# Second logits loop of a graph network: gathered rows turned one tile at a time, one relu of 64x512 in place of two of 64x256

## The chip, the cores and the metric

The kernel runs on one core of one Trainium2 chip. The metric is the device time of one execution in microseconds (us); where several executions were timed, their median is given. One execution was taken by the hardware profiler, and all rows below come from that one.

## The reference, cut to what matters

The model is two graph layers over N = 50000 nodes of C = 64 channels and E = 25000 edges, with a residual around each. The first layer holds two GATv2 blocks with H = 4 heads. In the second block, after a graph norm and a relu, the logits of each edge are formed from its source row, its destination row and its 16 edge attributes:

```python
h = jax.nn.relu(_graph_norm(x, batch, gn_weight[i], gn_bias[i], gn_mean_scale[i]))
xl = (h @ Wl).reshape(N, H, C); xr = (h @ Wr).reshape(N, H, C)
ee = (ea @ We).reshape(-1, H, C)
f = jax.nn.leaky_relu(xl[src] + xr[dst] + ee, NEG_SLOPE)
logits = jnp.einsum('ehc,hc->eh', f, att)
```

The edges are sorted by destination. After the two blocks the second layer, an edge network and a node network, follows.

## The kernel before, in words

The edges, padded to 25600, are cut into 200 tiles of 128 edges; four tiles are a chunk (`CT = 4`, `CH = 512` edges), so a pass over the edges has `NCH = 50` chunks. `edge_channels` (`HT`) holds 128 partitions x 25600 columns: the 64 channels of the source in partitions 0 to 63 and the 64 of the destination in 64 to 127. The stages run one behind the other: setup, first logits loop (about 315 to 562 us of the profiled execution), softmax, values, norm, the second logits loop (about 918 to 1202 us), softmax, values, edge network, node network. Between stages the engines meet at a barrier.

Both logits loops are `gat_logits`; `back` is true in the second, which runs over the chunks in reverse. In the second loop GpSimd gathers the source rows of the nodes from HBM with indirect DMAs, one per tile (L893), into a ring of 16 buffers `gs_rows` (`G`, 128 edges x 4 tiles x 64 channels). It is not part of the ring of the compute engines beyond that: it waits for an earlier chunk to land and for a buffer to be turned. Each compute engine then has its order written out by hand. For chunk index i:

- TensorE: `turn(i+2)` transposes the gathered rows into a PSUM bank (L998, two banks in turn); `project_self(i+1)` (L1014) multiplies the destination rows with `wself`; `logits(i-1)` (L1031); `project_edge(i)` (L1022) adds the products of the difference and the edge attributes. An fp32 matmul that is not a transpose stands in the trace as two.
- ScalarE: `hide_source(i+2)` (L1056) applies the norm's scale and bias and the relu to the turned rows and writes them to `edge_channels`; `hide(i+2)` does the same to the destination rows, once into `edge_channels` (L1064) and once into `gl_destination` (L1073); `rectify(i+1)` (two, L1080); `keep(i-1)` (L1087) copies logits out.
- DVE: `differ(i+2)` (L1150) subtracts destination from source; `spread_back(i+3)` (L1141) is a scan over the columns that spreads each destination's row over its edges; `set_apart(i)` (two, L1157) takes the negative part of the leaky relu off.

The semaphores tie these together: `project_self(i+1)` waits until `set_apart(i-1)` has freed its PSUM bank, `set_apart(i)` waits for `project_edge(i)` and stands behind `spread_back(i+3)` on DVE, `differ` waits for `hide` and `hide_source`, and `hide_source` waits for `turn` through `turned`, which the last transpose of a chunk raises by one; `sourced`, raised by the last relu, frees the PSUM bank for the turn two chunks later. SyncE issues the loads of edge attributes and the stores of logits.

In the first loop `turn` is four transposes of 128x128 per chunk (L1006), out of `edge_channels`, in which source and destination rows stand side by side; its two relus read the PSUM bank (L1069, L1073).

Of the kernel before, what the change touches and what calls it, by code (L numbers as in the profile page):

```python
# [20 lines left out]
ACT = mybir.ActivationFunctionType  # L21
AX = mybir.AxisListType.X

N, C, H, DE, E = 50000, 64, 4, 16, 25000
# [3 lines left out]
P = 128  # L28
# [6 lines left out]
TILES, CT = 200, 4  # L35
# [12 lines left out]
AHEAD = 16  # L48
# [848 lines left out]
def gat_logits(nc, block, held, a, m, b, table, fill):  # L897
# [6 lines left out]
    with ExitStack() as ctx:  # L904
# [11 lines left out]
        else:  # L916
# [9 lines left out]
        turned, sourced, hidden, differed, zs, ze, rs, apart, logit, kept, spread, filled, cleared = sems(  # L926
            held, nc, stage, "turned", "sourced", "hidden", "differed", "z_self", "z_edge", "relu_self", "apart", "logits", "kept",
            "spread", "filled", "cleared")
# [8 lines left out]
        def chunk(i, at=slice(0, P)):  # L937
            return HT[at, order[i] * CH:(order[i] + 1) * CH]
# [49 lines left out]
        @block.tensor  # L988
        def _(pe):
            def turn(i):  # L990
                k = i % 2
                if back:
                    pe.wait_ge(landed[k], 16 * CT * (i // 2 + 1))
                    if i >= 2:
                        pe.wait_ge(sourced, i - 1)
                    for j in range(CT // 2):
                        two = G[i % AHEAD][:, 2 * j:2 * j + 2, :].rearrange("p t c -> p (t c)")
                        last = nc.tensor.transpose(turn_bank[k][:, j * P:(j + 1) * P], two, m["ident"][:, :])  # L998
                else:
                    pe.wait_ge(landed[k], GATHERED * (i // 2 + 1))  # L1000
                    pe.wait_ge(joined, i + 1)
                    if i >= 2:
                        pe.wait_ge(hidden, 2 * (i - 1))
                    for j in range(CT):
                        t = i * CT + j
                        last = nc.tensor.transpose(turn_bank[k][:, j * P:(j + 1) * P], HT[:, t * P:(t + 1) * P], m["ident"][:, :])  # L1006
                last.then_inc(turned, 1)

            def project_self(i):
                pe.wait_ge(hidden, 2 * i + 2)  # L1010
                if i >= 2:
                    pe.wait_ge(apart, 2 * (i - 1))
                for f, of in enumerate((HD[i % 2][:, :], chunk(i, slice(C, P)))):
                    nc.tensor.matmul(z_bank[i % 2][f][:, :], m["wself"][f * C:(f + 1) * C, f * P:(f + 1) * P], of,  # L1014
                                     start=True, stop=False, skip_group_check=True).then_inc(zs, 1)

            def project_edge(i):
                pe.wait_ge(differed, i + 1)
                pe.wait_ge(loaded[i % RING], LOADED * (i // RING + 1))
                for f in range(2):  # L1020
                    pe.wait_ge(rs, 2 * i + f + 1)
                    nc.tensor.matmul(z_bank[i % 2][f][:, :], m["wedge"][:, f * P:(f + 1) * P], DA[i % RING][:, :],  # L1022
                                     start=False, stop=True, skip_group_check=True).then_inc(ze, 1)

            def logits(i):
                pe.wait_ge(apart, 2 * i + 2)
                if i >= 2:
                    pe.wait_ge(kept, i - 1)
                for n, (weight, of) in enumerate(((m["att"][:, 0, :], RS[i % 2][:, 0, :]), (m["att"][:, 1, :], RS[i % 2][:, 1, :]),
                                                  (m["linear"][:, :], DA[i % RING][:, :]))):  # L1030
                    last = nc.tensor.matmul(logit_bank[i % 2][n * LANE:(n + 1) * LANE, :], weight, of, start=True, stop=True)  # L1031
                last.then_inc(logit, 1)

            turn(0)
            turn(1)
            project_self(0)
            for i in range(NCH):
                if i + 2 < NCH:
                    turn(i + 2)
                if i + 1 < NCH:  # L1040
                    project_self(i + 1)
                if i:
                    logits(i - 1)
                project_edge(i)
            logits(NCH - 1)

        @block.scalar
        def _(act):
            AB = m["AB"]

            def hide_source(i):
                act.wait_ge(turned, i + 1)
                to = chunk(i, slice(0, C)).rearrange("c (j t p) -> c t j p", j=CT // 2, t=2)
                for t in range(2):
                    r = slice(t * C, (t + 1) * C)
                    last = nc.scalar.activation(to[:, t], turn_bank[i % 2][r, 0:CT // 2 * P].rearrange("c (j p) -> c j p", p=P),  # L1056
                                                ACT.Relu, bias=AB[r, 1:2], scale=AB[r, 0:1])
                last.then_inc(sourced, 1)

            def hide(i):  # L1060
                if back:
                    act.wait_ge(spread, i + 1)
                    of = SC[i % 2]
                    nc.scalar.activation(chunk(i, slice(C, P)), of[C:P, :], ACT.Relu, bias=AB[C:P, 1:2],  # L1064
                                         scale=AB[C:P, 0:1]).then_inc(hidden, 1)
                else:
                    act.wait_ge(turned, i + 1)
                    of = turn_bank[i % 2]
                    nc.scalar.activation(chunk(i), of[:, :], ACT.Relu, bias=AB[:, 1:2], scale=AB[:, 0:1]).then_inc(hidden, 1)  # L1069
                if i >= 2:  # L1070
                    act.wait_ge(differed, i - 1)
                    act.wait_ge(zs, 2 * (i - 1))
                nc.scalar.activation(HD[i % 2][:, :], of[C:P, :], ACT.Relu, bias=AB[C:P, 1:2], scale=AB[C:P, 0:1]).then_inc(hidden, 1)  # L1073

            def rectify(i):
                for f in range(2):
                    act.wait_ge(zs, 2 * i + f + 1)
                    if i >= 2:
                        act.wait_ge(logit, i - 1)
                    nc.scalar.activation(RS[i % 2][:, f, :], z_bank[i % 2][f][:, :], ACT.Relu,  # L1080
                                         bias=m["eem"][:, f:f + 1]).then_inc(rs, 1)

            def keep(i):
                act.wait_ge(logit, i + 1)
                if i >= 2:
                    act.wait_ge(stored[i % 2], 16 * PARTS * (i // 2))
                nc.scalar.activation(LR[i % 2][:, :], logit_bank[i % 2][0:PARTS * LANE, :], ACT.Identity,  # L1087
                                     bias=m["lin0"][:, 0:1]).then_inc(kept, 1)

            def prepare(i):  # L1090
                if back:
                    hide_source(i)
                hide(i)

            def square(i):
                if 0 <= i < NCH:
                    act.wait_ge(rows_landed[i % 2], GATHERED * (i // 2 + 1))
                    if i >= SUMS:
                        act.wait_ge(sum_kept[i % SUMS], 16 * (i // SUMS))
                    nc.scalar.activation(XR[i % SUMS][:, :, :], source_rows(i), ACT.Copy).then_inc(copied, 1)  # L1100
                    act.wait_ge(centred, i + 1)
                    if i >= 2:
                        act.wait_ge(varied, 2 * (i - 1) - 1)
                    nc.scalar.activation(SE[i % 2][:, :, :], CE[i % NORM][:, :, :], ACT.Square).then_inc(squared, 1)

            def root(i):
                if 0 <= i < NCH:
                    act.wait_ge(varied, 2 * i + 2)
                    nc.scalar.activation(RE[i % NORM][:, 3, :], RE[i % NORM][:, 2, :], ACT.Sqrt).then_inc(rooted, 1)

            if not back:
                for i in range(-5, -1):
                    root(i + 4)
                    square(i + 5)
            prepare(0)
            if not back:
                root(3)
                square(4)
            prepare(1)
            rectify(0)  # L1120
            for i in range(NCH):
                if i + 2 < NCH:
                    prepare(i + 2)
                if i + 1 < NCH:
                    rectify(i + 1)
                if not back:
                    root(i + 4)
                    square(i + 5)
                if i:
                    keep(i - 1)  # L1130
            keep(NCH - 1)
# [1070 lines left out]
```

## Time and profile before

| what | value |
|---|---|
| median of 3 runs | 2322.02 us (2318.8 to 2326.11) |
| the profiled execution's own time | 2320.97 us |
| its span, first to last instruction | 2318.9 us |
| mean granted TensorE clock | 0.845 of full speed |
| busy share TensorE / VectorE / ScalarE / GpSimd | 70% / 64% / 37% / 63% |

The span is 2.07 us shorter than the execution's own time. The shares are averages over all stages. The engines are named in rows as PE (TensorE matmul), PEld (TensorE weight load), DVE (VectorE), ACT (ScalarE), POOL (GpSimd), SP (SyncE); L998 is line 998 of the kernel. Starts are counted from the beginning of the span.

### The profile page before, as it was taken

What the parts mean: (1) busy time and instruction counts of PE and PEld (TensorE: products, weight loads), DVE (VectorE), ACT (ScalarE), POOL (GpSimd) and SP (SyncE); (2) the same over time, 40 slices, a digit from 0 to 9 for tenths busy, and PEclk for the clock granted to TensorE, in tenths of its full rate; (3) what the DMA queues carried; (4) which work ended last, traced back from release to release, by engine and by line L of the source; (5) the groups of instructions that cost most, each with busy time, mean ns of one, the idle gap of its engine ahead of it and who ended that gap; (6) DMA issues with size and microseconds to landing.
All of it is one profiled execution on the core that took longest, in us unless ns stands there. A gap on an engine that the chain in (4) does not pass through costs nothing. (4 is left out here: it accounts for less than half of the span.)

```text
span 2318.9 us, 26632 instructions
## 1 busy us (share of the span) xinstructions
PE 1613.7 (70%) x7359; PEld 908.0 (39%) x7359; DVE 1491.4 (64%) x2412; ACT 848.4 (37%) x1466; POOL 1457.1 (63%) x1436
## 2 busy tenths in 40 slices
PE   6618869887299991887854989806777576664345
PEld 6516733332144440222212444404444275653345
DVE  6765578885677673555646655516877576662587
ACT  5403357885000001888850000004545443341025
POOL 7767777772077776777711777757777478777101
PEclk9859989999599995899986999958888877775668
DMA  7826633433255541233322755436666354421667
GB/s 259 275 48 209 230 119 115 118 119 96 63 181 172 153 137 36 79 99 91 98 73 89 223 184 182 138 111 227 236 211 231 98 200 180 176 98 46 287 277 325
DMA packets 199879, 364.64 MB, mean 157 GB/s; under 512 B 60354, under 2 KB 116682, under 8 KB 199614
## 3 DMA queue, kind: packets, MB, share of 16 engines
q1 hardware_dynamic: 130990, 274.49, 34.3%
q0 software_dynamic: 46704, 52.62, 8.7%
q10 hardware_dynamic: 22048, 35.93, 4.6%
q8 instruction: 58, 0.95, 0.2%
q14 instruction: 79, 0.65, 0.1%
HBM read 242.86 MB, written 125.80 MB: 159 GB/s over the span
## 5 line engine op out<-in xcount | busy, mean ns | idle before, releaser
L1520 POOL DMA_INDIRECT table_x<-gv_out,sidx x200 | 194.8, 974 | 163.9 <-ACT gv_out L1502 106.3
L1520 POOL DMA_INDIRECT table_dy<-gv_out,sidx x200 | 194.8, 974 | 158.6 <-DVE gv_out L1452 98.9
L1520 POOL DMA_INDIRECT table_mean<-en_out,sidx x200 | 230.6, 1153 | 94.6 <-issue 59.5
L1774 POOL DMA_INDIRECT en_changes<-table_dy,gidx x200 | 226.3, 1131 | 76.4 <-issue 60.2
L893 POOL DMA_INDIRECT gs_rows<-table_x,gidx x200 | 203.6, 1018 | 72.9 <-issue 60.2
L412 POOL DMA_INDIRECT edge_channels<-in_x,gidx x200 | 205.0, 1025 | 67.5 <-issue 60.2
L412 POOL DMA_INDIRECT edge_channels<-table_x,gidx x200 | 192.1, 960 | 69.2 <-issue 60.7
L1387 PE MATMUL bank<-gv_weighted,wout 128*64 128x512 f32 x400 | 205.7, 639 | 25.8 <-DVE gv_weighted L1428 25.7
L1696 ACT ACTIVATE en_node_hidden<-bank,AB 128x384 f32<-128x384 f32 x66 | 43.9, 665 | 444.2 <-PE bank L1666 442.4
L1022 PE MATMUL bank<-gl_difference,wedge 80*128 80x512 f32 x400 | 200.5, 624 | 0.0
L1014 PE MATMUL bank<-gl_destination,wself 64*128 64x512 f32 x200 | 115.7, 660 | 81.9 <-DVE gl_self L1157 75.8
L1157 DVE SCALAR_TENSOR_TENSOR gl_self<-bank,gl_self 128x512 f32<-128x512 f32 x200 | 134.2, 689 | 47.5 <-PE bank L1022 43.7
L1080 ACT ACTIVATE gl_self<-bank,eem 128x512 f32<-128x512 f32 x200 | 126.6, 684 | 81.4 <-PE bank L1031 78.5
L1428 DVE TENSOR_TENSOR gv_weighted<-bank,gv_alpha 128x1024 f32<-128x1024 f32 x100 | 121.2, 1212 | 30.6 <-DMA gv_last<-last_row 13.9
L1370 PE MATMUL bank<-edge_channels,wdiff 128*128 128x512 f32 x200 | 113.7, 654 | 31.1 <-ACTq L208 31.1
L1445 DVE TENSOR_TENSOR_SCAN edge_channels<-gv_goes_on,edge_channels,bank 64x512 f32<-64x512 bf16 x98 | 124.1, 1267 | 16.5 <-PE bank L1387 16.3
L1150 DVE TENSOR_TENSOR gl_difference<-edge_channels,gl_destination 64x512 f32<-64x512 f32 x100 | 68.2, 682 | 101.5 <-ACT gl_destination L1073 53.3
L1653 PE MATMUL bank<-wmean,en_node_hidden 128*128 128x128 f32 x390 | 97.0, 337 | 46.6 <-DVE en_node_sum L1737 45.8
L1022 PEld LDWEIGHTS bank<-gl_difference,wedge 80*128 80x128 f32 x400 | 68.5, 191 | 136.8 <-issue 133.5
L1014 PE MATMUL bank<-edge_channels,wself 64*128 64x512 f32 x200 | 118.7, 675 | 0.0
L1502 ACT ACTIVATE gv_out<-bank 128x256 f32<-128x256 f32 x50 | 19.2, 384 | 270.7 <-DMA table_x<-gv_out,sidx 208.9
L1031 PE MATMUL bank<-gl_self,att 128*32 128x512 f32 x400 | 109.3, 626 | 3.4 <-DVE gl_self L1157 3.4
(289 smaller groups left out, 3852.2 us busy)
## 6 DMA issues: line engine op xcount, KB each, us to landing
gv_alpha<-alpha_row SPq DMA_DIRECT2D x400, 128.0 KB
h_channels<-in_xT SPq DMA_DIRECT2D x13, 960.0 KB, 7.8
table_x<-h_centred SPq DMA_DIRECT2D x13, 960.0 KB, 4.8
gb_rows<-table_x ACTq DMA_DIRECT2D x13, 960.0 KB, 6.3
table_x<-gb_next ACTq DMA_DIRECT2D x13, 960.0 KB, 8.3
en_node_sum<-in_x SPq DMA_DIRECT2D x13, 960.0 KB
en_node_change<-table_dy SPq DMA_DIRECT2D x13, 960.0 KB
en_node_first<-table_x SPq DMA_DIRECT2D x13, 960.0 KB
```

What stands on the lines that cost most here:

```text
L412: pool.indirect_dma_start(m["HT"][:, at:at + C], None, table[:, :], bass.IndirectOffsetOnAxis(ap=m["gidx"][:, t, side:side + 1], axis=0)). ...
L893: pool.indirect_dma_start(m["G"][i % AHEAD][:, j, :], None, m["T"][1][:, :], bass.IndirectOffsetOnAxis(ap=m["gidx"][:, t, 0:1], axis=0)).t ...
L1014: nc.tensor.matmul(z_bank[i % 2][f][:, :], m["wself"][f * C:(f + 1) * C, f * P:(f + 1) * P], of, start=True, stop=False, skip_group_check= ...
L1022: nc.tensor.matmul(z_bank[i % 2][f][:, :], m["wedge"][:, f * P:(f + 1) * P], DA[i % RING][:, :], start=False, stop=True, skip_group_check= ...
L1080: nc.scalar.activation(RS[i % 2][:, f, :], z_bank[i % 2][f][:, :], ACT.Relu, bias=m["eem"][:, f:f + 1]).then_inc(rs, 1)
L1157: nc.vector.scalar_tensor_tensor(RS[i % 2][:, f, :], z_bank[i % 2][f][:, :], 0.0, RS[i % 2][:, f, :], ALU.max, ALU.subtract).then_inc(apar ...
L1370: nc.tensor.matmul(diff_bank[c % 2][:, :], m["wdiff"][:, :], HT[:, c * CH:(c + 1) * CH], start=True, stop=True).then_inc(apart, 1)
L1387: last = nc.tensor.matmul(unit_bank[c % 2][0:C, :], m["wout"][:, f, :], V[c % 2][:, f, :], start=f == 0, stop=f == 1)
L1428: nc.vector.tensor_tensor(V[c % 2][:, :, :], diff_bank[c % 2][:, :].unsqueeze(1).to_broadcast([P, 2, CH]), AL[c % RING][:, :, :], ALU.mult ...
L1445: nc.vector.tensor_tensor_scan(HT[0:C, first:first + CH], CB[c % RING][0:C, :], unit_bank[c % 2][0:C, :], HT[0:C, first - 1:first] if c el ...
L1520: pool.indirect_dma_start(table[:, :], bass.IndirectOffsetOnAxis(ap=m["sidx"][:, t:t + 1], axis=0), OE[k][:, j, :], None, bounds_check=N - ...
L1774: pool.indirect_dma_start(G[p % RING][:, j, :], None, m["DY"][:, :], bass.IndirectOffsetOnAxis(ap=m["gidx"][:, t, 0:1], axis=0)).then_inc( ...
```

## The change

In the second loop, `turn` makes four transposes of one tile each (128 edges x 64 channels into 64 partitions x 128 columns) in place of two transposes of two tiles side by side (128 x 128). The turned rows of a chunk then lie in partitions 0 to 63 of the whole bank, 512 columns in the order of the edges, and `hide_source` is one activation of 64x512 in place of two of 64x256 that each took one half of the partitions and wrote every second run of 128 columns. The first loop is not touched.

```diff
                     if i >= 2:
                         pe.wait_ge(sourced, i - 1)
-                    for j in range(CT // 2):
-                        two = G[i % AHEAD][:, 2 * j:2 * j + 2, :].rearrange("p t c -> p (t c)")
-                        last = nc.tensor.transpose(turn_bank[k][:, j * P:(j + 1) * P], two, m["ident"][:, :])
+                    for j in range(CT):
+                        last = nc.tensor.transpose(turn_bank[k][0:C, j * P:(j + 1) * P], G[i % AHEAD][:, j, :], m["ident"][:, :])
...
             def hide_source(i):
                 act.wait_ge(turned, i + 1)
-                to = chunk(i, slice(0, C)).rearrange("c (j t p) -> c t j p", j=CT // 2, t=2)
-                for t in range(2):
-                    r = slice(t * C, (t + 1) * C)
-                    last = nc.scalar.activation(to[:, t], turn_bank[i % 2][r, 0:CT // 2 * P].rearrange("c (j p) -> c j p", p=P),
-                                                ACT.Relu, bias=AB[r, 1:2], scale=AB[r, 0:1])
-                last.then_inc(sourced, 1)
+                nc.scalar.activation(chunk(i, slice(0, C)), turn_bank[i % 2][0:C, :], ACT.Relu, bias=AB[0:C, 1:2],
+                                     scale=AB[0:C, 0:1]).then_inc(sourced, 1)
```

## Rows read from the trace of the kernel before

**Rows 1.** Waits, 934 to 1187 us: waiter <- releaser: us in total, times, longest us

```profile
PE bank L1014 <- DVE gl_self L1157: 49.4, 47, 1.4
...
DVE gl_difference L1150 <- ACT gl_destination L1073: 42.7, 25, 2.3
...
ACT edge_channels L1056 <- PE bank L998: 11.5, 47, 1.0
```

**Rows 2.** Timeline of two chunks: start us, us, engine, line, operation [idle before <- releaser]

```profile
1045.67 0.66 PE L1014 MATMUL bank<-gl_destination,wself 64*128 64x512 f32 x1 [1.37 <-DVE gl_self L1157]
...
1047.72 1.99 PE L1022 MATMUL bank<-gl_difference,wedge 80*128 80x512 f32 x4
...
1049.06 0.68 ACT L1087 ACTIVATE gl_logits_row<-bank,lin 96x512 f32<-96x512 f32 x1
1049.21 1.29 DVE L1157 SCALAR_TENSOR_TENSOR gl_self<-bank,gl_self 128x512 f32<-128x512 f32 x2
1049.54 0.38 PE L998 MATMUL bank<-ident,gs_rows 128*128 128x128 f32 x2
1049.96 1.14 ACT L1056 ACTIVATE edge_channels<-bank,AB 64x256 f32<-64x256 f32 x2 [0.22 <-PE bank L998]
1050.65 0.66 PE L1014 MATMUL bank<-gl_destination,wself 64*128 64x512 f32 x1 [0.72 <-DVE gl_self L1157]
...
1051.12 0.81 ACT L1064 ACTIVATE edge_channels<-gl_spread,AB 64x512 f32<-64x512 f32 x1
...
1051.96 0.81 ACT L1073 ACTIVATE gl_destination<-gl_spread,AB 64x512 f32<-64x512 f32 x1
...
1052.80 0.69 DVE L1150 TENSOR_TENSOR gl_difference<-edge_channels,gl_destination 64x512 f32<-64x512 f32 x1 [2.30 <-PE bank L1031]
...
1053.52 1.28 DVE L1141 TENSOR_TENSOR_SCAN gl_spread<-gl_goes_back,gl_spread,edge_channels 64x512 f32<-64x512 bf16 x1
...
1054.84 1.29 DVE L1157 SCALAR_TENSOR_TENSOR gl_self<-bank,gl_self 128x512 f32<-128x512 f32 x2
...
1056.27 0.66 PE L1014 MATMUL bank<-gl_destination,wself 64*128 64x512 f32 x1 [1.37 <-DVE gl_self L1157]
```

**Rows 3.** Windows: stretch, length, busy PE, PEld, DVE, ACT, POOL, PEclk, DMA, GB/s

```profile
330.00:545.00 215.00, 193.25 (x777) 71.75 (x776) 187.47 (x476) 172.12 (x346) 157.36 (x164) 1.00 0.41 116
...
917.00:938.00 21.00, 13.20 (x30) 4.38 (x30) 10.36 (x12) 13.36 (x20) 16.12 (x17) 0.50 0.28 72
...
979.00:982.50 3.50, 3.50 (x11) 0.41 (x11) 1.97 (x2) 1.30 (x2) 2.59 (x4) 0.53 0.44 127
```

**Rows 4.** Timeline of TensorE: starts of project_self, second loop

```profile
934.83 1.19 PE L1014 MATMUL bank<-gl_destination,wself 64*128 64x512 f32 x1 [1.20 <-DVE gl_self L1157]
...
1142.66 0.84 PE L1014 MATMUL bank<-gl_destination,wself 64*128 64x512 f32 x1 [1.37 <-DVE gl_self L1157]
...
1149.24 0.67 PE L1014 MATMUL bank<-gl_destination,wself 64*128 64x512 f32 x1 [0.72 <-DVE gl_self L1157]
...
1186.63 0.66 PE L1014 MATMUL bank<-gl_destination,wself 64*128 64x512 f32 x1 [1.36 <-DVE gl_self L1157]
```

**Rows 5.** Timeline of TensorE in the first logits loop

```profile
426.07 0.60 PE L1006 MATMUL bank<-ident,edge_channels 128*128 128x128 f32 x4
427.18 0.66 PE L1014 MATMUL bank<-gl_destination,wself 64*128 64x512 f32 x1 [0.51 <-DVE gl_self L1157]
```

**Rows 6.** Single lines, duration ns min/median/max: edge network's turn; gl_destination in both loops

```profile
L1858 PEld LDWEIGHTS bank<-ident,en_centred x200: 108/112/178, 1567.7 to 1840.6; 128*64 128x64 f32 x100
L1858 PE MATMUL bank<-ident,en_centred x200: 272/273/423, 1567.7 to 1840.8; 128*64 128x128 f32 x100
...
L1073 ACT ACTIVATE gl_destination<-bank,AB x50: 774/775/777, 317.3 to 557.0; 64x512 f32<-64x512 f32 x50
```

**Rows 7.** The tile gs_rows: gathers and turns (first and last start), landing

```profile
L893 POOL DMA_INDIRECT gs_rows<-table_x,gidx x200: 943/947/1884, 905.4 to 1171.3; - x100
...
L998 PE MATMUL bank<-ident,gs_rows x100: 270/274/476, 917.9 to 1185.0; 128*128 128x128 f32 x100
...
DMA to landing us min/median/max: 2.3/2.7/4.5
```

## Prediction, made before the change was run

> **What bounds the kernel now.** The change lies in the second logits loop alone, so I read that loop and not the shares of the page. First the waits of the stretch in which it runs steadily: TensorE waits 47 times, once per chunk, for DVE before it projects a destination; ScalarE waits 47 times for the turn of the gathered rows, 0.24 us each; half of DVE's waits for its difference end with ScalarE's `gl_destination` [rows 1]. So three engines wait in a ring and none of them is full.
>
> Then the timeline of two chunks, which shows the ring [rows 2]. Call the start of `project_self` S. From S = 1045.67: logits, then edge products at 1047.72 (1.99 long), the two transposes of the turn at 1049.54 (0.38), ScalarE's two relus on them at 1049.96 (1.14), its relu of the destination rows at 1051.12 and that of `gl_destination` at 1051.96, DVE's difference at 1052.80, its scan at 1053.52, its pair of `set_apart` at 1054.84, and behind that the S after next, 1056.27. Each step starts within 0.2 us of the end of the one before. This is ring C: 10.60 us, and it sets S two chunks on.
>
> A second, shorter ring sets the next S: 1045.67, edge products end at 1049.71, the second half of `set_apart` ends at 1050.50, S = 1050.65. That is ring E, 4.98 us, and no relu and no turn lies in it. In the loop steps of 4.98 and 5.62 us therefore alternate, and TensorE idles 0.72 and 1.37 us before S [rows 2]. What ring C loses, the long step loses, until it too is 4.98.
>
> Third, the granted clock by stretch [rows 3]. The loop starts at the lower level of 1.2 GHz (0.50 until 938 us), then has 2.4 GHz but for four falls of 3.4 us, of which the first is shown (the others at 1033.7, 1088.2 and 1142.8). Each follows one of the 1.37 us idles. In a fall a step of 4.98 takes 6.58 us: S goes from 1142.66 to 1149.24 [rows 4], so a fall costs 1.60. The first logits loop, where the same wait leaves 0.51 us idle, has clock 1.00 from 330 to 545 us in all its steps [rows 3, 5].
>
> The count closes: from S = 934.83 to S = 1186.63 are 251.80 us [rows 4]; 23 passes of ring C make 243.8, four falls 6.4, which leaves 1.6 for the first pass at half clock.
>
> **The change, part by part.**
>
> *Turn.* Two 128x128 transposes become four of 64 columns each. In the first loop four 128x128 take 0.60 us from the first start to the last end [rows 5]. The edge network has transposes of exactly the new form (128x64 weights): one takes 273 ns, its weight load 112 ns [rows 6], so loads one behind the other would give 3 x 0.112 + 0.273 = 0.61, the same. Two take 0.38 [rows 2]. So the turn ends 0.22 later. TensorE has room for it: it idles at least 0.72 behind the turn. At half clock I take it doubled, 0.44.
>
> *Relu.* Two of 64x256 (1.16 us from the start of the first to the next instruction [rows 2]) become one of 64x512. The trace has the same form, a PSUM source with pointer scale and bias, in the first loop's `gl_destination`: 775 ns [rows 6]. With the 0.02 us from one ScalarE instruction to the next that is 0.795, so 0.365 is saved. Bounds: 0.70 by ScalarE's 96x512 `keep`, which reads PSUM with a bias alone (0.68), and 0.84 by the 64x512 relus from SBUF (0.81 and the gap behind) [rows 2], that is 0.46 to 0.32 saved. I take 0.365, from the row of the same form.
>
> The Trainium skill ("ScalarE: Activation LUTs", What ACT_TABLE_LOAD costs) gives 186 ns + 0.833 ns per column, some 93 ns for each pointer operand, and 93 ns of overlap between neighbours. That makes 585 and 799 ns, near the 775 of the row; but by its overlap the pair would take 1.08 where the timeline has 1.14, and the saving would shrink to 0.28, the whole sum to 1.3 us. The pair in the trace shows no overlap, and the trace decides.
>
> *Sum on ring C.* -0.365 + 0.22 = -0.145 us per pass (bounds -0.24 and -0.10), so 10.455 us per two chunks, steps of 4.98 and 5.475. Ring E contains neither edit, and two of its steps (9.96) stay below ring C. Times 23 passes: 3.3 us (2.3 to 5.5). ScalarE is free when the longer turn ends: its `keep` ends at 1049.74, the turn then ends at 1050.14 [rows 2]. The first pass, at half clock, is nearly even: 0.44 against 0.365.
>
> *Clock falls.* The idle before the long S shrinks by both terms: 1.37 - 0.145 - 0.22 = 1.00 us; the short one to 0.50. At 1.37 four of 23 idles were followed by a fall, at 0.51 in the first loop none was. 1.00 lies between; by proportion 4 x (1.00 - 0.51) / (1.37 - 0.51) = 2.3 falls would stay. I take two, an estimate: two less are 3.2 us.
>
> *No floor in the way.* The last gather is issued at 1171.3, takes 0.95 and lands 2.7 later, at 1175.0; its turn now starts at 1185.0 by its second transpose, 1184.9 by the first [rows 7]. The loop could come 9.9 us earlier before it waited for rows. No DMA, no queue and no semaphore is moved: the turn still gives one increment per chunk and the relu one. The next stage starts when the loop ends, so a gain passes on.
>
> **Sum.** 3.3 + 3.2 = 6.5 us off the profiled execution's own 2320.97, that is 2314.5. The median of the runs shown is 1.05 above that execution; with it I forecast 2315.5.
>
> **Rivals.**
>
> 1. *All four falls stay.* Gain 3.3, time 2318.7. For it: the idle stays long, and from the end of the edge products to the long S hardly anything changes (5.62 - 4.04 = 1.58 us before, 1.44 after [rows 2]), as what leaves the idle is mostly filled by transposes. The Trainium skill ("TensorE: Matmul & The Clock Gate", Part 4) says that a transpose doesn't count as a busy TensorE in the way a matmul does. By that rule the falls would stay. The trace neither shows nor refutes it: in the first loop the stretch from the end of the edge products (0.17 after the turn's start, as here) to S is 0.94 us, and the clock holds [rows 2, 5].
>
> 2. *All four falls go.* 3.3 + 6.4 = 9.7 us, just short of the 9.9 at which the gathers would bound it; time 2312.3. For it: the clean first loop with the same four-transpose turn. Against: 1.00 us is still twice its idle.
>
> 3. *Relu and turn cancel.* If the single relu saves only the 0.22 that the turn costs (it would have to take 0.94 us), the time stays 2322. Against: the 512-column relus shown take 0.78 to 0.81 us [rows 2, 6].
>
> 4. *More falls, slower.* A loop of 10.455 instead of 10.60 us meets the clock's changes elsewhere, and more of its 23 long idles could be followed by one. Each costs 1.60, so from the third further fall (3.3 / 1.60 = 2.1) the change loses; a fall after every second long idle, 12 in place of 4, gives 12.8 - 3.3 = 9.5 us more, 2331.5. Against: the idle gets shorter, not longer.
>
> **How the numbers follow.** 0.3% is 7 us, about what a measurement of this kernel can tell from no change. Chances: forecast 0.44, rival 1 0.25, rival 2 0.18, rival 3 0.06, rival 4 0.07. The forecast's gain of 6.5 stands right below the bound; as medians of three scatter by some us (the runs go from 2318.8 to 2326.11), I count nearly half of it as faster (0.20), the rest as the same. Of rival 1 0.03 is faster, 0.22 same; of rival 2 0.15 and 0.03; rival 3 is the same; of rival 4 0.05 is slower, 0.02 same. Together faster 0.38, same 0.57, slower 0.05. The range: at the low end rival 2 with the better bound of the sum, cut by the gathers at 9.9 us and with 3 us of scatter, 2309; at the high end rival 3 and one more fall's scatter, 2323.5. Only rival 4 and odd scatter lie outside.
>
> **What would show it.** Steps of 4.98 and about 5.47 us between the starts of `project_self`; four transposes in 0.60 us; one relu of 64x512 at about 775 ns; 1.00 and 0.50 us of idle before S; two falls of the clock between 938 and 1190 us; the loop's last S some 6 us earlier against its first. The prediction is wrong if the relu is followed by the destination relu later than 0.83 us after its start, if the four transposes of 64 columns come further apart than 0.11 us, if a matmul of the turn waits for a gather, or if the number of falls is not between one and three.

## The result and the profile after

| what | before | changed |
|---|---|---|
| median of 11 runs | 2322.02 us (2313.84 to 2333.64) | 2311.33 us (2304.61 to 2316.91) |
| the profiled execution's own time | 2320.97 us | 2311.03 us |
| its span | 2318.9 us | 2309.1 us |

The ratio is 0.9954, 95% interval [0.994, 0.9968]: 7.4 to 13.9 us faster, 10.7 by the medians. The gain is larger than the 6.5 us forecast, and the time lies inside the range; of the cases it is rival 2, no falls of the clock.

The timeline of two chunks of the changed kernel answers to [rows 2] (line 1013 is `project_self`, 1021 the edge products, 997 the turn, 1052 the one relu, 1059, 1068, 1145, 1136 and 1152 the steps behind it):

```profile
1047.95 0.66 PE L1013 MATMUL bank<-gl_destination,wself 64*128 64x512 f32 x1 [0.51 <-DVE gl_self L1152]
...
1049.99 1.98 PE L1021 MATMUL bank<-gl_difference,wedge 80*128 80x512 f32 x4
...
1051.82 0.60 PE L997 MATMUL bank<-ident,gs_rows 128*64 128x128 f32 x4
...
1052.46 0.77 ACT L1052 ACTIVATE edge_channels<-bank,AB 64x512 f32<-64x512 f32 x1 [0.44 <-PE bank L997]
1053.26 0.81 ACT L1059 ACTIVATE edge_channels<-gl_spread,AB 64x512 f32<-64x512 f32 x1
1053.41 0.66 PE L1013 MATMUL bank<-gl_destination,wself 64*128 64x512 f32 x1 [1.00 <-DVE gl_self L1152]
...
1054.09 0.81 ACT L1068 ACTIVATE gl_destination<-gl_spread,AB 64x512 f32<-64x512 f32 x1
...
1054.93 0.68 DVE L1145 TENSOR_TENSOR gl_difference<-edge_channels,gl_destination 64x512 f32<-64x512 f32 x1 [1.66 <-ACT gl_destination L1068]
...
1055.64 1.28 DVE L1136 TENSOR_TENSOR_SCAN gl_spread<-gl_goes_back,gl_spread,edge_channels 64x512 f32<-64x512 bf16 x1
...
1056.96 1.29 DVE L1152 SCALAR_TENSOR_TENSOR gl_self<-bank,gl_self 128x512 f32<-128x512 f32 x2
...
1058.39 0.66 PE L1013 MATMUL bank<-gl_destination,wself 64*128 64x512 f32 x1 [0.51 <-DVE gl_self L1152]
```

Ring C is the same chain of steps, now 1058.39 - 1047.95 = 10.44 us. The turn takes 0.60 where it took 0.38, the relu 0.80 to the next instruction where the pair took 1.16. The long step is 5.46, the short one 4.98, and the idles ahead of S are 1.00 and 0.51, as worked out.

The waits of 934 to 1180 us answer to [rows 1]: TensorE waits 14 us less in all, and ScalarE waits longer for each turn (22.8 / 47 = 0.49 us, before 0.24), since the turn ends later and its own work is shorter.

```profile
PE bank L1013 <- DVE gl_self L1152: 35.2, 47, 1.0
...
ACT edge_channels L1052 <- PE bank L997: 22.8, 47, 1.7
```

The windows answer to [rows 3]. The clock is at its lower level until 941.5 us, where it was 938 before, and then does not fall once:

```profile
917.00:941.50 24.50, 17.25 (x41) 6.26 (x42) 10.86 (x12) 13.54 (x19) 18.71 (x20) 0.50 0.30 65
941.50:1190.00 248.50, 212.03 (x852) 75.40 (x851) 151.36 (x187) 196.47 (x281) 173.28 (x173) 1.00 0.36 96
```

The starts of `project_self` close the count, as [rows 4] did before: the first step behind the low clock takes 7.57 us, and from 943.44 to the last S at 1183.79 are 240.35 us, 23 passes of 10.45, with nothing left over for falls.

```profile
935.87 1.19 PE L1013 MATMUL bank<-gl_destination,wself 64*128 64x512 f32 x1 [0.51 <-DVE gl_self L1152]
...
943.44 0.66 PE L1013 MATMUL bank<-gl_destination,wself 64*128 64x512 f32 x1 [0.51 <-DVE gl_self L1152]
```

Across the loop, from the third S to the last, the two profiles differ by 256.78 - 247.92 = 8.9 us; the rest of the 9.8 us between the spans lies outside it, 1.0 us more ahead of the third S and 2.0 us less behind the last.

### The profile page after: what moved, and what is told of

Read it like the earlier page. It is cut to its first block and busy times, and to the rows that moved or that the text cites. A ratio compares the mean times of both kernels' runs of the same rounds, so it can differ in the third digit from the quotient of the medians.

```text
span 2309.1 us, 26782 instructions
## 1 busy us (share of the span) xinstructions
PE 1615.4 (70%) x7459; PEld 913.8 (40%) x7459; DVE 1491.6 (65%) x2412; ACT 829.9 (36%) x1416; POOL 1448.5 (63%) x1436
```

## The experiments

The theory: ring C lost 0.365 us of relu and gained 0.22 of turn, 23 times; and the falls of the clock went because TensorE idles less ahead of S (theory I). Against the first half stands that the turn is hidden and the relu did it all. Against the second stand two others: that only stretches without products (matmuls that are not transposes) count, by which transposes would not help (theory II), and that the falls hang on how the loop's period meets the clock (theory III).

### The same two kernels again

No edit; each was profiled a second time.

> The kernel before, unchanged, profiled once more. If the four falls belong to the loop (to its long idle of 1.37 us at a period of 10.60 us), there are four again, five passes of ring C apart, with steps of 6.58 us. If they came from that one execution, their number and places differ.

> The changed kernel, unchanged, profiled once more. If the missing falls belong to the loop, all steps behind the start are again 4.98 and 5.47 us and no fall is seen. If not, one to four falls. The clock's rise at the start may come some us earlier or later, as the first profile has it 3 us later than the kernel before.

Measured: the kernel before 1.0012 [0.9996, 1.0028] against itself, the changed one 0.9935 [0.9912, 0.9957] against the kernel before. The windows of the kernel before have two falls this time, not four:

```profile
942.00:1022.00 80.00, 63.80 (x240) 21.62 (x240) 49.09 (x61) 69.41 (x107) 61.46 (x60) 1.00 0.33 98
1022.00:1026.00 4.00, 3.55 (x10) 0.71 (x10) 2.27 (x3) 1.89 (x3) 3.04 (x4) 0.57 0.39 119
1026.00:1171.00 145.00, 117.06 (x441) 39.88 (x438) 88.16 (x108) 125.27 (x192) 109.88 (x108) 1.00 0.33 97
1171.50:1176.00 4.50, 3.52 (x10) 0.56 (x10) 2.80 (x4) 2.40 (x4) 0.27 (x1) 0.63 0.20 71
```

The changed kernel has none again:

```profile
941.50:1190.00 248.50, 212.59 (x852) 75.47 (x846) 152.16 (x189) 197.95 (x282) 175.86 (x175) 1.00 0.33 95
```

So falls come again in this loop (a step of 6.63 us, behind an idle of 1.35), but their number and their places are those of one execution. From the third S to the last the second pair takes 254.60 and 246.80 us; over both pairs the loop gains 8.3 us on average, of which ring C is 23 x 0.15 = 3.5, and the falls, four less in one pair and two in the other, are 3 x 1.6 = 4.8. The steps at the start, while the clock is low, scatter by about a microsecond between executions of one kernel, with no side to it.

### The turn alone

The changed kernel, with the relu split in two again:

```diff
-                nc.scalar.activation(chunk(i, slice(0, C)), turn_bank[i % 2][0:C, :], ACT.Relu, bias=AB[0:C, 1:2],
-                                     scale=AB[0:C, 0:1]).then_inc(sourced, 1)
+                for t in range(2):
+                    w = slice(t * CH // 2, (t + 1) * CH // 2)
+                    last = nc.scalar.activation(chunk(i, slice(0, C))[:, w], turn_bank[i % 2][0:C, w], ACT.Relu, bias=AB[0:C, 1:2],
+                                                scale=AB[0:C, 0:1])
+                last.then_inc(sourced, 1)
```

> The turn alone: four transposes of 64 columns, and still two relus of 64x256, now of the two halves of the columns. By my sum only the turn's 0.22 us enters ring C: 10.82 us per two chunks, steps of 4.98 and 5.84, idles before S of 0.50 and 1.37. 23 passes cost 5.1 us. If the clock falls with the length of TensorE's idle (theory I), the long idle is 1.37 as in the kernel before and about four falls stay: about 2327, 0.2% slower than before. If only the stretch without products counts (theory II), that is 1.80 us and there are four falls or more: 2327 or slower. If the falls hang on how the loop's period meets the clock's own rhythm (theory III), their number is open. Rival to the sum: if the turn is hidden and all of the gain came from the relu, ring C stays 10.60 and the time 2322.

Measured: 2318.06 us, ratio 0.9975 [0.9954, 0.9997]. Faster than before, where 2327 was expected. One reason stands in the timeline: the pair of relus takes 1.01 us, not 1.14.

```profile
1054.43 1.01 ACT L1054 ACTIVATE edge_channels<-bank,AB 64x256 f32<-64x256 f32 x2 [0.44 <-PE bank L997]
1055.47 0.81 ACT L1062 ACTIVATE edge_channels<-gl_spread,AB 64x512 f32<-64x512 f32 x1
1055.63 0.66 PE L1013 MATMUL bank<-gl_destination,wself 64*128 64x512 f32 x1 [1.24 <-DVE gl_self L1155]
```

Ring C is 10.69 us here (steps of 4.98 and 5.71): 10.60 + 0.22 - 0.12 = 10.70. The turn is not hidden. The other reason is the clock: behind the start it doesn't fall, with 1.24 us of idle, where four falls were expected.

```profile
951.00:1193.00 242.00, 202.99 (x814) 72.50 (x813) 146.46 (x181) 202.47 (x318) 172.36 (x167) 1.00 0.33 94
```

The profile alone doesn't show a gain: at the start the clock rose at 930.5 us and was low again from 937 to 951, and from the third S to the last are 255.7 us, where the two profiles of the kernel before have 256.8 and 254.6. That this kernel is faster rests on the timed ratio.

### The pair of relus on one half of the partitions

The kernel before, with another source for the second relu:

```diff
-                    last = nc.scalar.activation(to[:, t], turn_bank[i % 2][r, 0:CT // 2 * P].rearrange("c (j p) -> c j p", p=P),
-                                                ACT.Relu, bias=AB[r, 1:2], scale=AB[r, 0:1])
+                    last = nc.scalar.activation(to[:, t], turn_bank[i % 2][0:C, 0:CT // 2 * P].rearrange("c (j p) -> c j p", p=P),
+                                                ACT.Relu, bias=AB[0:C, 1:2], scale=AB[0:C, 0:1])
```

> The kernel before, whose second relu reads partitions 0 to 63 of the bank again instead of 64 to 127: every second tile gets the rows of its neighbour. In the run with the turn alone the pair of relus took 1.01 us, in the kernel before 1.14. If it is the other half of the partitions that keeps the second relu from starting before the first has ended, the pair takes 1.01 to 1.04 here, ring C is about 10.48 and the kernel is 2 to 3 us faster. If it is the output written in every second run of 128 columns, the pair stays at 1.14 and ring C at 10.60.

Measured: 2309.72 us, ratio 0.996 [0.994, 0.998]. The output is still written in every second run of 128 columns, and the pair takes 1.01:

```profile
1051.36 1.01 ACT L1056 ACTIVATE edge_channels<-bank,AB 64x256 f32<-64x256 f32 x2 [0.22 <-PE bank L998]
1052.40 0.81 ACT L1064 ACTIVATE edge_channels<-gl_spread,AB 64x512 f32<-64x512 f32 x1
```

So it is the second relu's reading of the other 64 partitions (bank, scale and bias) that kept it from overlapping the first. Whether the step from one half to the other costs the overlap, or that the second read partitions 64 to 127 and wrote 0 to 63, is not separated. Nor is reading the same partitions always enough: the two relus of the destination rows both read 64 to 127, write different halves, and start 0.84 us apart at 0.81 us each [rows 2]; why is not shown. Ring C is 10.47 (4.98 and 5.49), 3 us less in 23 passes; this profile has one fall, at an idle of 1.23:

```profile
1062.50:1067.00 4.50, 3.98 (x11) 0.91 (x12) 2.34 (x3) 2.04 (x4) 3.47 (x4) 0.62 0.42 113
```

### The relu alone

The changed kernel, with two transposes of 128x128 in its turn again:

```diff
-                    for j in range(CT):
-                        last = nc.tensor.transpose(turn_bank[k][0:C, j * P:(j + 1) * P], G[i % AHEAD][:, j, :], m["ident"][:, :])
+                    for j in range(CT if i < 2 else CT // 2):
+                        two = G[i % AHEAD][:, 2 * (j % 2):2 * (j % 2) + 2, :].rearrange("p t c -> p (t c)")
+                        last = nc.tensor.transpose(turn_bank[k][:, j * P:(j + 1) * P], two, m["ident"][:, :])
```

> The relu alone: two transposes of 128x128 as before and one relu of 64x512 over the whole bank; half of the columns it reads are then old rows of an earlier chunk, so half of the source rows in this loop are not the right ones. By my sum ring C loses the relu's 0.365 alone: 10.235 us, steps of 4.98 and 5.25, idles 0.72 and 1.00; 23 passes give 8.4 us. Theories I and II: no falls (idle 1.00, stretch 1.21), 6.4 more, less some 1 us at the start: 13 to 14 us faster than before, 2308 to 2309, unless the gathers bound the end of the loop. Theory III: the number of falls is open, each 1.6. Rival to the sum: if the turn's 0.22 was hidden, this kernel runs like the changed one, 2311, with ring C at 10.45.

Measured: 2308.07 us, ratio 0.9923 [0.9895, 0.9951], as the sum has it. The timeline shows 10.235 almost to the digit (steps of 4.98 and 5.25), with a turn of 0.38 and an idle of 1.00; the window has no fall.

```profile
1102.24 0.38 PE L998 MATMUL bank<-ident,gs_rows 128*128 128x128 f32 x2
1103.62 0.66 PE L1014 MATMUL bank<-gl_destination,wself 64*128 64x512 f32 x1 [1.00 <-DVE gl_self L1153]
...
1108.61 0.66 PE L1014 MATMUL bank<-gl_destination,wself 64*128 64x512 f32 x1 [0.73 <-DVE gl_self L1153]
```

```profile
942.00:1180.00 238.00, 197.59 (x743) 66.93 (x740) 149.95 (x186) 196.10 (x279) 170.39 (x174) 1.00 0.34 98
```

With the two runs before it, both terms of ring C, the turn's and the relu's, are shown one by one.

### The idle filled, with transposes and with products

The kernel before, with work behind the turn that nothing reads; in the second run the four transposes are two fp32 products of the identity.

```diff
                 last.then_inc(turned, 1)
+                if back:
+                    if i:
+                        pe.wait_ge(sourced, i)
+                    for j in range(4):
+                        nc.tensor.transpose(turn_bank[1 - k][:, (2 + j % 2) * P:(3 + j % 2) * P], m["ident"][:, :], m["ident"][:, :])
```

> The kernel before, with four more transposes of the identity (128x128) behind each turn, after the turn's increment, into the unused half of the other turn bank: TensorE is busier by 0.43 to 0.45 us where it idles, and neither ring gets longer: ring C 10.60, idles 0.28 and 0.93. Theory I (idle of any kind): the four falls go, 6 us faster than before, 2316. Theory II (a transpose does not count): the stretch without products stays 1.58, four falls, 2322. Theory III (the loop's period decides): the period is the same, four falls, 2322.

> The kernel before, with two more products of the identity (128x128, fp32, two passes each, about 0.43 us in all) in the same place. Ring C 10.60, idles 0.28 and 0.93. Theories I and II: the four falls go, 6 us faster than before, 2316. Theory III: four falls, 2322. With the run before: both fast is theory I, only this one fast is theory II, neither is theory III.

Measured: 2313.52 us, ratio 0.9966 [0.9946, 0.9987], and 2315.06 us, 0.997 [0.9952, 0.9987]. More work, and both are faster. With the transposes:

```profile
1054.28 0.38 PE L998 MATMUL bank<-ident,gs_rows 128*128 128x128 f32 x2
1054.50 0.60 PE L1012 MATMUL bank<-ident 128*128 128x128 f32 x4
1056.02 0.66 PE L1019 MATMUL bank<-gl_destination,wself 64*128 64x512 f32 x1 [0.92 <-DVE gl_self L1162]
...
1061.00 0.66 PE L1019 MATMUL bank<-gl_destination,wself 64*128 64x512 f32 x1 [0.29 <-DVE gl_self L1162]
```

```profile
951.50:1190.00 238.50, 211.46 (x903) 84.53 (x900) 145.65 (x179) 205.41 (x315) 170.62 (x167) 1.00 0.33 95
```

With the products:

```profile
1054.23 0.61 PE L1012 MATMUL bank<-ident 128*128 128x128 f32 x4
1055.77 0.66 PE L1020 MATMUL bank<-gl_destination,wself 64*128 64x512 f32 x1 [0.93 <-DVE gl_self L1163]
```

```profile
941.00:1190.00 249.00, 220.44 (x938) 90.19 (x935) 151.15 (x186) 212.13 (x325) 178.42 (x175) 1.00 0.33 95
```

The steps are those of the kernel before (4.98 and 5.62), the period too; only the idle is filled to 0.92 and 0.93, and the falls are gone in both. So a period of 10.60 us doesn't bring the falls by itself (against theory III), and transposes fill as well as products (against theory II). For each filler that is one profile, and the count of the kernel before differs by two between its own; the two timed ratios stand beside it. With the transposes the clock went up at 931, down again from 938 to 951 us, and then stayed. The runs with the turn alone and with the extra relu of 64x128 below have the same, so the start is a thing of its own and not due to the filler.

### The long idle given back

The changed kernel with an extra relu from the same bank into a tile of its own, of 64x128, in the second run of 64x256:

```diff
+                nc.scalar.activation(SX[i % 2][:, 0:1 * P], turn_bank[i % 2][0:C, 0:1 * P], ACT.Relu, bias=AB[0:C, 1:2],
+                                     scale=AB[0:C, 0:1])
                 nc.scalar.activation(chunk(i, slice(0, C)), turn_bank[i % 2][0:C, :], ACT.Relu, bias=AB[0:C, 1:2],
```

> The changed kernel with one more relu of 64x128 from the same bank into a tile of its own, ahead of the relu of 64x512. It adds about 0.35 us to ring C alone: 10.80 us per two chunks, steps of 4.98 and 5.82, idles before S 0.51 and 1.35, as long as the long idle of the kernel before, with the turn of the changed kernel. The length of the idle as the only cause: about four falls, as before. If the idle must be longer behind the longer turn, or the period of 10.60 us had its part in it: fewer or none. 23 passes cost 8 us against the changed kernel.

> As the run before, with an extra relu of 64x256: ring C about 10.91, steps of 4.98 and 5.93, long idle 1.46. The length of the idle as the only cause: at least four falls. With the run before: falls in both, the idle alone; only in this one, the idle with a bound above 1.35 here; in neither, the idle of the kernel before was not enough by itself.

Measured: 2320.82 us, ratio 0.9986 [0.9967, 1.0005], and 2324.59 us, 0.9998 [0.9984, 1.0013]. The rings are as worked out: the extra relu moves the next by 0.35 us, steps of 4.98 and 5.82 (idle 1.34), and of 4.98 and 5.92 (idle 1.45). The first has no fall behind its start:

```profile
1050.80 0.45 ACT L1053 ACTIVATE gl_extra<-bank,AB 64x128 f32<-64x128 f32 x1 [0.44 <-PE bank L998]
1051.15 0.76 ACT L1055 ACTIVATE edge_channels<-bank,AB 64x512 f32<-64x512 f32 x1
```

```profile
952.00:1195.00 243.00, 201.79 (x812) 72.26 (x811) 145.46 (x181) 205.87 (x316) 172.84 (x167) 1.00 0.34 94
```

The second has two:

```profile
1037.00:1042.00 5.00, 3.62 (x10) 0.70 (x10) 3.20 (x4) 2.81 (x4) 3.78 (x5) 0.66 0.38 97
...
1180.00:1185.00 5.00, 3.55 (x13) 0.69 (x11) 3.27 (x5) 2.92 (x5) 0.00 (x0) 0.68 0.15 57
```

So the length of the idle is not the only cause. Idles of 0.92 to 1.00 us had no fall in five profiles, those of 1.23 to 1.45 had 0, 0, 1, 2, 2 and 4 in six. All of these counts leave out the start of the loop. What sets the number in the second group, and whether the loop's period has a part in it, stays open.

### The ring made shorter, with and without the change

In both kernels ScalarE makes `gl_destination` ahead of its other relu of the destination rows, and DVE's difference waits for that alone (on ScalarE the two activations change places; on DVE:)

```diff
-                dve.wait_ge(hidden, 2 * i + 2)
+                dve.wait_ge(hidden, 2 * i + (1 if back else 2))
```

> The changed kernel, in whose second loop ScalarE makes gl_destination ahead of the relu into edge_channels, and DVE's difference waits for the former alone. That takes 0.83 us out of ring C: 10.45 - 0.83 = 9.62, below two steps of ring E (9.96). By the rings all steps are then 4.98 and 23 passes give 11.3 us. By the gathers they can't: the last gathered rows land only 5.6 us before their turn in the changed kernel, so I expect 5 to 6 us less than the changed kernel and waits of TensorE for gs_rows at the end of the loop. Rival: the gathers get faster with the loop, and the time falls by 11.

> The same order of ScalarE in the kernel before, with its two transposes and two relus: ring C 10.60 - 0.83 = 9.77, also below 9.96. If the change is worth only what it takes out of ring C (and the falls), it is worth nothing here: the same steps of 4.98 and the same time as the run before, within 2 us. If the relu's 0.365 us counts by ScalarE's load and not by the ring, this kernel stays behind the run before by 3 us or more.

Measured: with the change 2299.11 us, ratio 0.9897 [0.9871, 0.9923], the fastest kernel of the study; without it 2302.13 us, 0.9909 [0.9887, 0.9932]. The steps are 4.98 in both through the first half, then 5.2 to 5.5, for the gathers now end last. Two starts of `project_self` in the first half, a later turn of the first kernel, and its wait from 934 to 1175 us:

```profile
1002.84 0.66 PE L1013 MATMUL bank<-gl_destination,wself 64*128 64x512 f32 x1 [0.51 <-DVE gl_self L1153]
...
1007.82 0.67 PE L1013 MATMUL bank<-gl_destination,wself 64*128 64x512 f32 x1 [0.51 <-DVE gl_self L1153]
```

```profile
1152.82 0.63 PE L997 MATMUL bank<-ident,gs_rows 128*64 128x128 f32 x4 [0.74 <-DMA gs_rows<-table_x,gidx]
```

```profile
PE bank L997 <- DMA gs_rows<-table_x,gidx: 16.1, 22, 0.9
```

The same wait of the second:

```profile
PE bank L998 <- DMA gs_rows<-table_x,gidx: 18.9, 22, 1.0
```

From the second S to the last they take 247.8 and 248.7 us, against 255.1 and 254.0 in the two profiles of the changed kernel: with the change 6.7 us less on average, not the 11.3 that the rings allow. Through the first half, where no gather bounds them, the two kernels have the same steps, and their loops differ by 0.9 us in all. Their medians, of four runs each, lie 3.0 us apart, which was the mark set for ScalarE's load; but the intervals of the ratios overlap, and the two profiled executions took 2300.66 and 2300.49 us. So no gain off ring C is shown, and one of a few us is not ruled out.

## Why the prediction was right, and where it missed

- **What bounds the loop.** Right. Rings C and E, the steps of 4.98 and 5.47 and the idles of 0.51 and 1.00 came as worked out; the runs with the turn alone, the relu alone and the longer relu moved ring C, and that alone, by what was put into it.
- **Turn and relu.** Right to 0.01 us: 0.60 and 0.80 us, -0.15 per pass, 3.5 us. The row of the same form in another loop was the right price. What the price of the old pair held was not seen: 0.13 of its 1.16 us were an overlap that the second relu lost by reading the other partitions. The Trainium skill ("ScalarE: Activation LUTs", What ACT_TABLE_LOAD costs) says that neighbouring activations overlap by 93 ns. The pairs of relus from PSUM that read the same partitions agree (2 x 0.555 - 1.01 = 0.10 us); the pair of the kernel before did not overlap.
- **Clock falls.** The step that missed, in its size: "2.3 falls would stay. I take two". None stayed in two profiles, so rival 2 came in place of the forecast. By the prediction's own last sentence, which calls it wrong if the falls are not between one and three, it was wrong in this step. Two things were wrong in it. Four was taken as the count of the kernel, and a second profile has two. And the proportion between an idle of 0.51 and one of 1.37 assumed a count that grows evenly with the idle, where 1.24 and 1.34 had none and 1.45 two. The two errors partly cancel: two falls less were forecast and three on average measured, 4.8 us for 3.2, so the sum of 6.5 came nearer to the loop's 8.3 than its working earned. That a shorter idle goes with fewer falls was right in direction: filling it, with ring and period kept, left no fall in a single profile for each filler, and both fillers are faster by their timed ratios. But the length of the idle is not the whole cause, which stays open.
- **Rival 1, its rule.** The filler of transposes alone left an idle of 0.92 us and no fall behind the start, and its ratio is 0.9966. The Trainium skill ("TensorE: Matmul & The Clock Gate", Part 4) has transposes not counting as products do; this profile and this ratio speak against it for this loop.
- **Rivals 3 and 4.** Fell: relu and turn don't cancel, and no profile of the changed kernel shows a fall.
- **No floor.** Right for this change: no matmul of the turn waits for a gather in the list of waits, and its weight loads wait at most 0.2 us, as before. The gathers did not stand still, though: the last one of the changed kernel is issued at 1168.0, so it lands at 1168.0 + 0.95 + 2.7 = 1171.6, 3.4 us earlier than before, and its turn starts at 1177.2, 7.7 us earlier. Of 9.9 us of room 5.6 are left, and the next gain met the gathers.

```profile
L893 POOL DMA_INDIRECT gs_rows<-table_x,gidx x200: 940/944/1724, 906.5 to 1168.0; - x100
L997 PEld LDWEIGHTS bank<-ident,gs_rows x200: 108/111/178, 919.0 to 1177.4; 128*64 128x64 f32 x100
```

- **What is left.** The profiles account for 8.3 us in the loop; the medians of 11 runs differ by 10.7. The interval holds both, and the 2 us between them are not settled. The stages behind the loop, which no run edits, could hold them: from the last S to the end of the span the thirteen profiles have 1118.9 to 1127.3 us.

## What to carry to other kernels

Where no engine is full, follow the timeline until the chain closes on itself and price a change only by what it puts into or takes out of that ring: four instructions in place of two were a gain because the one that they shorten stood in the same ring at a higher price, and the same change showed no gain in the steps once that ring was no longer the longest. Count what one profile shows of the granted clock in a second profile before a sum is built on it. And ask of every gain how far the next limit is: here the gathers were 5.6 us away.

## What the runs showed of the hardware

- A pair of 64x256 activations from PSUM into partitions 0 to 63 takes 1.14 us when the second reads partitions 64 to 127, and 1.01 when both read 0 to 63, with the output in one run or in every second run of 128 columns.
- The granted clock fell from 2.4 to 1.2 GHz for some 3.4 us at a time behind TensorE idles of 1.23 to 1.45 us, in some executions and not in others, each fall for 1.6 us of the loop; work that nothing reads, put into that idle, made the kernel faster (0.9966 and 0.997).
